# Down-projection of a mixture of experts, split by output columns instead of by hidden rows

### What does this kernel compute?

```
logits = einsum('bsd,de->bse', tensor, Wr) + br
probs = softmax(logits)
topv, topi = top_k(probs, 2)
gate = sum(one_hot(topi, 16) * topv[..., None], axis=-2)
h = relu(einsum('bsd,edh->bseh', tensor, W1) + b1)      # 256 -> 1024
y = einsum('bseh,ehm->bsem', h, W2) + b2                # 1024 -> 256
out = einsum('bse,bsem->bsm', gate, y)
```

### What does the change do?

`down` is split by output columns: column group j computes output columns 64j to 64j+63 over all eight blocks of hidden rows. This takes 32 calls of 64 columns instead of 8 calls of 256. `fold`, `ypart` and their semaphores are gone; DVE copies the result from PSUM to `ysb`, and ACT instead of SP issues the store. The ring has six weight buffers; the two new ones lie over tensors of earlier layers, and `xrow` moves to make room. SP's and PE's loops over experts are written out.

```diff
-RING = 4
+RING = 6
...
-        wexp = sb("wexp", [P, RING, WCOLS])
+        wexp = sb("wexp", [P, 4, WCOLS])
+        ring = [wexp[:, u, :] for u in range(4)]
+        ring += [front[:, (SUBTILES + 2) * DB * SUB:(SUBTILES + 2) * DB * SUB + WCOLS], mid[:, RT * D:RT * D + WCOLS]]
...
-        up_bank, part_bank, y_bank = bank[3], bank[6], bank[0]
+        up_bank, y_bank = bank[3], bank[6]
...
 # SP
+            sp.wait_ge(v_full, VNUM["fc", 1, DB - 1] + 1)
+            load_expert(4)
+            sp.wait_ge(v_full, VNUM["out", 1, DB - 1] + 1)
+            load_expert(5)
...
-            def store_block(i):
-
-                sp.wait_ge(y_ready, i + 2)
-                sp.dma_start(slot_rows[bass.ds(i * SUB, SUB), :].rearrange("t (j c) -> j t c", j=COLS),
-                             ysb[:, bass.ds(i, 1), :].rearrange("p o c -> p (o c)")).then_inc(y_out, 16)
...
+            for e in range(EXPERTS - RING):
+                end = sp.value_load(starts[0:1, e + 1:e + 2], min_val=FEWEST, max_val=SUBTILES)
+                sp.wait_ge(down_done, end + 1)
+                load_expert(RING + e)
...
 # PE
             def down(u):

-                w2 = wexp[:, u, DB * HIDDEN:].rearrange("p (m n) -> p m n", m=HB)
-                for x in range(HB // COLS):
+                w2 = ring[u][:, DB * HIDDEN:].rearrange("p (m n) -> p m n", m=HB)
+                for m in range(HB):
                     for j in range(COLS):
-                        m = j * (HB // COLS) + x
-                        mm = nc.tensor.matmul(part_bank[j * SUB:(j + 1) * SUB, 0:D], hidT[:, m * SUB:(m + 1) * SUB],
-                                              w2[:, m, :], start=x == 0, stop=x == HB // COLS - 1,
-                                              skip_group_check=True)
+                        js = slice(j * DB * SUB, (j + 1) * DB * SUB)
+                        mm = nc.tensor.matmul(y_bank[j * SUB:(j + 1) * SUB, 0:DB * SUB], hidT[:, m * SUB:(m + 1) * SUB],
+                                              w2[:, m, js], start=m == 0, stop=m == HB - 1, skip_group_check=True)
                 mm.then_inc(down_done, 1)

             def step(i, u, following):
...
                     up(following)
-                pe.wait_ge(parts_ready, i + 1)
                 pe.wait_ge(y_ready, i + 1)
-                fold()
                 pe.wait_ge(hid_ready, i + 2)
                 down(u)
...
 # ACT, at the end of an iteration of its loop
-                y_block(i)
-            y_block(end)
+                store_block(i)
+            store_block(end)
...
 # DVE
-            def parts(i):
-
-                dve.wait_ge(down_done, i + 1)
-                dve.wait_ge(folded_y, i + 1)
-                nc.vector.tensor_copy(ypart, part_bank[:, 0:D]).then_inc(parts_ready, 1)
...
+            def y_block(i):
+
+                dve.wait_ge(down_done, i + 2)
+                nc.vector.tensor_copy(ysb[:, bass.ds(i + 1, 1), :].rearrange("p o c -> p (o c)"), y_bank[:, 0:DB * SUB]
+                                      ).then_inc(y_ready, 1)
...
                     .to_broadcast([P, HB, SUB]), ALU.add).then_inc(hid_biased, 1)
-                parts(i)
-            parts(end)
+                y_block(i)
```

More of the change, by code:

```diff
@@ L72, in _columns @@
                     ("tri", P), ("attmask", AW), ("tri16", EXPERTS + 1), ("slots16", RT * EXPERTS),
-                    ("limits", LIMITS), ("iota16", EXPERTS), ("foldm", SUB),
+                    ("limits", LIMITS), ("iota16", EXPERTS),
                     ("iota32", SUB), ("iotas", SUBTILES), ("token", RT), ("chunk", 1)):
@@ L165, in vit_tower_kernel @@
         vec = sb("vec", [P, NVEC])
-        spec = sb("spec", [P, 5 * DB * D])
+        mid = sb("mid", [P, PB * TOKENS + 5 * DB * D])
+        spec = mid[:, PB * TOKENS:]
         specw = spec[:, 0:2 * DB * D].rearrange("p (x k n) -> p x k n", x=2, k=DB)
@@ L193, in vit_tower_kernel @@
         bias = sb("bias", [P, SUBTILES, HB])
-        wexp = sb("wexp", [P, RING, WCOLS])
-        patchm = sb("patchm", [P, PB * TOKENS])
+        wexp = sb("wexp", [P, 4, WCOLS])
+        patchm = mid[:, 0:PB * TOKENS]
+        ring = [wexp[:, u, :] for u in range(4)]
+        ring += [front[:, (SUBTILES + 2) * DB * SUB:(SUBTILES + 2) * DB * SUB + WCOLS], mid[:, RT * D:RT * D + WCOLS]]
         xpatch = patchm[:, :].rearrange("p (k n) -> p k n", k=PB)
@@ L205, in vit_tower_kernel @@
         base = patchm[:, 0:RT * D].rearrange("p (t c) -> p t c", t=RT)
-        xrow = patchm[:, RT * D:2 * RT * D].rearrange("p (t c) -> p t c", t=RT)
         vals = spec[0:AW, 0:len(ATT) * HEADS // 2 * PAIRW].rearrange("p (t a n) -> p t a n", t=len(ATT), n=PAIRW)
@@ L215, in vit_tower_kernel @@
         sqlast = keym[:, 0:DB * TOKENS].rearrange("p (k n) -> p k n", k=DB)
+        xrow = keym[:, 0:RT * D].rearrange("p (t c) -> p t c", t=RT)
         sq = keym[:, :].rearrange("p (h k n) -> p h k n", h=2, k=IB)
@@ L219, in vit_tower_kernel @@
             "p (m e n) -> p m e n", m=DB, e=HPB)
-        turned, biased, hidT, ypart = (keym[:, i * CH:(i + 1) * CH] for i in range(4))
+        turned, biased, hidT = (keym[:, i * CH:(i + 1) * CH] for i in range(3))
         xsT_now, xs_now = (keym[:, 4 * CH + i * DB * SUB:4 * CH + (i + 1) * DB * SUB] for i in range(2))
@@ L351, in vit_tower_kernel @@
         down_done = sem("down_done")
-        parts_clear, parts_ready = sem("parts_clear"), sem("parts_ready")
-        folded_y = sem("folded_y")
         y_ready = sem("y_ready")
@@ L397, in _, with load_expert @@
             sp.dma_start(b1s[:, :, :], b1).then_inc(rest_in, 16)
-            for e in range(RING):
+            def load_expert(e):
+                u = e % RING
+                sp.dma_start(ring[u].rearrange("p (x c) -> p x c", x=PIECES),
+                             experts[e].rearrange("x p c -> p x c")).then_inc(w_in[u], 16)
+            for e in range(4):
                 if e == 1:
                     sp.wait_ge(v_full, VNUM["score", len(UNITS) - 1] + 1)
-                sp.dma_start(wexp[:, e, :].rearrange("p (x c) -> p x c", x=PIECES),
-                             experts[e].rearrange("x p c -> p x c")).then_inc(w_in[e], 16)
-            sp.wait_ge(zeros_ready, 1)
+                load_expert(e)
             sp.dma_start(slot_rows.rearrange("(t p) c -> p t c", p=P),
                          zeros.unsqueeze(1).to_broadcast([P, SLOTS // P, D])).then_inc(zeros_out, 16)
+            sp.wait_ge(v_full, VNUM["fc", 1, DB - 1] + 1)
+            load_expert(4)
+            sp.wait_ge(v_full, VNUM["out", 1, DB - 1] + 1)
+            load_expert(5)
             whole = TOKENS // P
@@ L891, in up @@
             def up(u):
-                w1 = wexp[:, u, 0:DB * HIDDEN].rearrange("p (k n) -> p k n", k=DB)
+                w1 = ring[u][:, 0:DB * HIDDEN].rearrange("p (k n) -> p k n", k=DB)
                 for k in range(DB):
@@ L931, in _ @@
             pe.sem_inc(down_done, 1)
-            pe.sem_inc(folded_y, 1)
             pe.wait_ge(slots_ready, 2)
@@ L937, in expert_end @@
             def expert_end(e):
[L939 to L949, removed]
-                    first, end = end, following_end
[L951 to L961, removed]
+                return pe.value_load(starts[0:1, e + 1:e + 2], min_val=FEWEST, max_val=SUBTILES)
+            first, end = 0, expert_end(0)
+            for e in range(EXPERTS):
+                with pe.Fori(first, end - 1) as i:
+                    step(i, e % RING, e % RING)
+                if e < EXPERTS - 1:
+                    following_end = expert_end(e + 1)
+                    pe.wait_ge(w_in[(e + 1) % RING], 16 * ((e + 1) // RING + 1))
+                    step(end - 1, e % RING, (e + 1) % RING)
+                    first, end = end, following_end
+            step(end - 1, (EXPERTS - 1) % RING, None)
             pe.wait_ge(y_ready, end + 1)
-            fold()
-            pe.wait_ge(y_ready, end + 2)
             pe.wait_ge(picked, 3)
@@ L1107, in _ @@
                 rows("hrow", base, t)
[L1109 to L1113, removed]
             def fetch_rows(s):
@@ L1119, in fetch_rows, with store_block @@
                                      ).then_inc(rows_fetched, 1)
+            def store_block(i):
+                act.wait_ge(y_ready, i + 1)
+                nc.scalar.dma_start(slot_rows[bass.ds(i * SUB, SUB), :].rearrange("t (j c) -> j t c", j=COLS),
+                                    ysb[:, bass.ds(i, 1), :].rearrange("p o c -> p (o c)")).then_inc(y_out, 16)
             act.sem_inc(hid_ready, 1)
-            act.sem_inc(y_ready, 1)
             fetch_rows(0)
@@ L1423, in _ @@
                                            in1=below[:, :], op0=ALU.is_ge, op1=ALU.mult).then_inc(member_ready, 1)
[L1424 to L1428, removed]
             dve.wait_ge(exped, 1)
@@ L1443, in next_rows @@
                 nc.vector.transpose(xsT_now, xs_now).then_inc(xs_ready, 1)
-            def parts(i):
-                dve.wait_ge(down_done, i + 1)
```

(19 more changed lines are left out.)

### What does the profiler show before the change?

The page is one execution under the profiler, slowest core; times in us unless marked ns, Lnnn a source line. Parts: engine busy times, 40 slices in busy tenths (PEclk is TensorE's granted clock), DMA queues, the critical chain, the costliest instruction groups (busy, mean ns, idle before and its releaser), DMA issues.

```text
span 351.6 us, 9144 instructions
## 1 busy us (share of the span) xinstructions
PE 298.0 (85%) x3115; PEld 197.6 (56%) x3116; DVE 188.9 (54%) x461; ACT 127.5 (36%) x372; POOL 112.7 (32%) x124
## 2 busy tenths in 40 slices
PE   4999799999998999999998359989999899957300
PEld 3767586766675677777777335545555455434200
DVE  0202959798874675244414545656676576643440
ACT  1014076697773234144316103334444333332000
POOL 0000214354453002032000177777777720000460
PEclk9999999899999999999996658999999999998755
DMA  7997000000029930000000113998874996971150
GB/s 250 385 406 260 0 0 3 1 0 2 2 59 406 397 110 2 0 0 2 0 0 8 64 27 78 369 358 297 287 240 125 303 327 228 368 278 26 54 153 9
DMA packets 25588, 51.74 MB, mean 147 GB/s; under 512 B 9200, under 2 KB 14222, under 8 KB 25310
## 3 DMA queue, kind: packets, MB, share of 16 engines
q1 hardware_dynamic: 22974, 48.06, 38.5%
q0 software_dynamic: 2592, 3.38, 3.8%
HBM read 46.26 MB, written 5.18 MB: 146 GB/s over the span
## 4 chain that ended last, share of the span: by engine, by line
PE 68%; DVE 10%; DMA 6%; issue 5%; SPq 4%; POOL 3%; ACT 1%; DVEq 0%; ACTq 0%; POOLq 0%
PE bank L548 23%; PE bank L896 11%; PE bank L914 10%; PE bank L662 5%; DMA wexp<-in_experts 4%; PE bank L700 3%; DVE rstd L1165 3%; PE bank L591 3%; SPq L419 2%; PE bank L686 2%; POOL spec L514 2%; PE bank L778 2%; PE bank L659 2%; PE bank L904 2%; PE bank L781 1%
## 5 line engine op out<-in xcount | busy, mean ns | idle before, releaser
L496 POOL DMA_INDIRECT front<-x_rows,source x66 | 63.4, 961 | 52.8 <-DVEq L1417 33.0
L896 PE MATMUL bank<-wexp,keym 128*32 128x256 f32 x832 | 57.9, 397 | 13.2 <-issue 5.0
L914 PE MATMUL bank<-wexp,keym 128*32 128x256 f32 x832 | 56.8, 390 | 0.0
L896 PEld LDWEIGHTS bank<-wexp,keym 128*32 128x32 f32 x832 | 24.6, 112 | 38.9 <-issue 21.6
L548 PE MATMUL bank<-flows,front 128*128 128x296 f32 x144 | 38.9, 416 | 2.4 <-DVE rot L1208 1.1
L1131 ACT ACTIVATE keym<-keym 128x256 f32<-128x256 f32 x52 | 21.7, 417 | 49.3 <-DVE keym L1464 45.2
L548 PEld LDWEIGHTS bank<-flows,front 128*128 128x128 f32 x144 | 26.8, 190 | 12.4 <-DVE rot L1208 1.6
L1443 DVE STREAM_TRANSPOSE keym<-keym 128x64 f32<-128x64 f32 x53 | 13.0, 245 | 38.1 <-PE bank L896 30.6
L914 PEld LDWEIGHTS bank<-wexp,keym 128*32 128x32 f32 x832 | 23.5, 111 | 9.6 <-issue 0.8
L465 POOL TENSOR_TENSOR patchm<-patchm,rden 111x444 f32<-111x444 f32 (+1 forms) x24 | 20.2, 843 | 23.7 <-DVE rden L1249 23.6
L1464 DVE TENSOR_TENSOR keym<-keym,bias 128x256 f32<-128x256 f32 x52 | 22.1, 425 | 7.4
(11 more groups left out here) (178 smaller groups left out, 469.6 us busy)
## 6 DMA issues: line engine op xcount, KB each, us to landing
wexp<-in_experts SPq DMA_DIRECT2D x16, 2048.0 KB
slot_rows<-zerot SPq DMA_DIRECT2D x1, 2176.0 KB, 24.2
patchm<-in_patches SPq DMA_DIRECT2D x2, 888.0 KB, 9.3
slot_rows<-flows SPq DMA_DIRECT2D x53, 32.0 KB
front<-x_rows,source POOLq DMA_INDIRECT x66, 4.0
front<-in_inproj_w SPq DMA_DIRECT2D x1, 1024.0 KB
front<-in_conv_w SPq DMA_DIRECT2D x1, 1024.0 KB
spec<-in_spec_c SPq DMA_DIRECT2D x3, 256.0 KB, 4.0
```

The costliest lines, as they stand in the source:

```text
L496: nc.gpsimd.indirect_dma_start(out=xs[:, n, :], out_offset=None, in_=x_chunks, in_offset=bass.IndirectOffsetOnAxis(source[:, n:n + 1], 0)) ...
L896: mm = nc.tensor.matmul(up_bank[j * SUB:(j + 1) * SUB, 0:CH], xsT_now[:, k * SUB:(k + 1) * SUB], w1[:, k, j * CH:(j + 1) * CH], start=k == ...
L914: mm = nc.tensor.matmul(part_bank[j * SUB:(j + 1) * SUB, 0:D], hidT[:, m * SUB:(m + 1) * SUB], w2[:, m, :], start=x == 0, stop=x == HB // ...
```

### What were the times without the change?

| what | value |
|---|---|
| time, median of 3 runs | 351.68 us (351.35 to 352.97) |
| time of the profiled execution | 353.47 us |
| span of the profiled execution | 351.6 us |
| busy share PE / DVE / ACT / POOL | 85% / 54% / 36% / 32% |
| up, L896, 832 passes | 57.9 us busy |
| down, L914, 832 passes | 56.8 us busy |
| fold, L904, 424 passes | 16.8 us busy |
| DVE copy of the partial sums, L1449, x53 | 22.1 us busy, 417 ns each |
| ACT copy of the folded result, L1112, 128x64, x53 | 223 ns each |
| DVE transpose of a block's rows, L1443, 128x64, x53 | 245 ns each |
| first up of the loop | starts at 207.44, takes 1.97 us at granted clock 0.50 |
| a wait for weights late in the loop | 12.74 us on the chain that ended last, from 304.17 |

### What did the forecast say?

It took a ring of DVE and PE to bind the loop, now taking turns at 3.45 us a block. First transpose 209.7, 51 periods 176, last block 3, tail 26 give 414, up to 2 less: 412 us, range 388 to 440.

### Faster or slower?

New time over old: 1.231, so slower.

The kernel after takes 434.06 us (median of 4, 432.24 to 439.65), the kernel before 351.94 us beside it: ratio 1.231, 95% interval 1.223 to 1.239. It is 82 us slower. The profiled execution took 432.24 us and spans 430.4 us.

What follows compares the result with a forecast made beforehand.

Steps and rivals of the forecast that it cites:

- DVE waits for down(i) before it transposes up(i+1), so the period becomes a sum of 3.2 to 3.6 us: Expert loop: DVE's wait and copy precede the transpose PE needs; period goes from 1.88 to say 3.45 us.
- The reason given, that there is one up bank: Expert loop: with one up bank, PE stands still until DVE's transpose; transpose's end to start of down is 1.15 us.
- 64 passes at 20 ns each: Down-projection: about 1.45 us to its last result at the short passes' 20 ns, or 1.07 if pass count is free.
- 51 periods are 176 us: Expert loop, first transpose to last: 51 block periods of say 3.45 us take 176 us.
- The start: Beginning of the expert loop: the first transpose comes at 209.7 us.
- the last block: End of the expert loop: the last block takes 3 us, putting the last result at 388 us.
- the tail: From the loop's last result to the kernel's end: stays 26 us.
- Waits for weights vanish: Expert loop: no more waits for weights, since an expert now lasts over 10 us.
- The clock should hold: PE in the loop: full clock holds at 55% busy; at half clock each period would grow by nearly 2 us.
- Removing the fold helps: Expert loop: removing the fold's eight short passes, hidden behind the up-projection, helps; no size given.
- the ring of the kernel before: Expert loop before the change: a ring of DVE and PE binds it, 1.88 us a block.

### Why was the prediction right, and which terms were off?

**Main cause.** The kernel became 82 us slower (351.9 to 434.1, ratio 1.231) because DVE now ends each iteration by waiting for `down` of the same block. It must pass this wait before it transposes the next block's up-projection. That transpose leads to the next `down` on two paths of equal length: through another `up` on PE, which needs the only up bank, and through the bias and the ReLU of the transposed block. So transpose, bias, ReLU, `down` and copy follow one another, where they overlapped with those of the neighbouring block: the period of a block rose from 1.88 to 3.56 us in quiet stretches, that is in blocks after POOL's last gather of rows and without a gap in a product. Two runs show the cause from both sides. With the copy alone put one block later in the kernel after, the time fell from 434 to 379.5 us; with the copy alone put into the block's own iteration in the kernel before, with nothing else changed, it rose from 354 to 413 us. The 51 periods from the first block to the last say the same without what varies ahead of the loop: 193.8 us and 136.4, 112.1 and 171.2.

**Second cause.** The split makes four times as many passes for the same columns. Ratios to the kernel before, for both factors (the two kernels with 16 passes and no fold leave the four partial sums unadded, so their output isn't the layer's):

| | copy one block later | copy in the own iteration |
|---|---|---|
| `down` in 16 passes of 256 columns, no fold | 1.005 | 1.202 |
| `down` in 64 passes of 64 columns | 1.060 (rolled, 4 buffers), 1.065 (written out, 6 buffers) | 1.230 (rolled, 4 buffers), 1.231 (the kernel after) |

The order costs 0.197 of the time before with 16 passes and about 0.17 with 64, that is 60 to 70 us. The 64 passes cost 0.055 (some 20 us) where PE is nearly saturated, and 0.029 (some 10 us by the ratios) where it stands for much of each block anyhow. Where their price lies is seen in the kernel with the copy one block later, after the gathers: from the first pass of `down` to the next `up` it takes 1.24 to 1.30 us in the middle of an expert, against 0.88 to 0.89 in the kernel before, though both products are busy for about 1.1 us. Where PE also loads the next expert's end it takes 1.75 to 1.81 against 1.26, and in the block behind that load 0.99 against 0.88. The 20 us are an average of 0.38 us for each of the 52 blocks.

**"DVE waits for down(i) before it transposes up(i+1), so the period becomes a sum of 3.2 to 3.6 us."** Right, link by link: 1.24 us from the transpose's end to the start of `down` (forecast 1.15), 1.26 from there to the copy (forecast 1.22 to 1.60, with a release of 0.15 for which no row was given; from the last pass shown to the copy it was 0.16), 0.64 from the start of the copy to that of the large transpose (forecast 0.4), 0.41 for it. Two terms were off and cancelled. The copy takes 0.22 us, but 0.25 us of DVE's issue time follow it, at the turn of its loop. And `down` wasn't as slow as feared. The reason given, that there is one up bank, is half of it: the bias and the ReLU of the same block fill the 1.24 us as fully as `up` does (transpose's end 301.12, ReLU's end 302.22, `up`'s end 302.24), so they would hold `down` with a second up bank too.

**"64 passes at 20 ns each."** A step mis-sized both ways. In quiet stretches the 64 passes started (1.10 - 0.22)/63 = 14 ns apart and were busy no longer than the 16 long ones. The 20 ns came from short passes at half clock, a poor model. The Trainium skill, page "TensorE: Matmul & The Clock Gate", section "Wait — 56ns, not 53.3ns?", has a floor of about 25 ns from start to start however short a product is; this trace has 14 ns with four column groups, so the measurement decides. By that floor `down` alone would be an estimated 1.6 us; its result was copied 1.26 us after its first start. Elsewhere, though, 64 passes are done later than their records show: while POOL gathered rows, the copy began 0.33 us later after `down` than with 16 passes.

**"51 periods are 176 us."** The step that failed in size: they took 193.8 us. 5 us of the 18 missing are a quiet period of 3.56 instead of 3.45. The other 12.5 us are blocks that weren't quiet: the first eight took 8 us more than eight quiet ones (three at 1.2 GHz, 4.9 to 5.0 us each; one held up by a gap of 1.87 us within `down`), ten at 3.88 us while POOL gathered rows took 3.3 more, and one late gap about 1. I had priced 51 blocks by one quiet block. Most of this is the 64 passes again: in the kernel after with 16 passes the 51 periods took 182.8 us, 11 less, with only the first two blocks over 3.6 us. The start (207.6 for 209.7), the last block (3 us) and the tail (26 us) came as forecast. So the time, 434 us, lies near the upper end of 388 to 440, and the point, 412, was 22 low.

**"Waits for weights vanish."** PE has no wait for a weight transfer in the list of the loop's waits. But that is due to the slow pace and not to the two more buffers: with four buffers and rolled loops it has none either, and the ratio is 1.230.

**"The clock should hold."** It did from 231 us to the end of the loop: 1.00 from 300 to 310 us with PE busy 60%. Before that it was 0.50 for the first two blocks and once more from 227.6 to 230.8 us; PE had been busy for 1.34 of the 4 us from 223 to 227. At half clock a block took 4.9 to 5.0 us, 1.4 more than a quiet one, where the forecast had nearly 2. The Trainium skill, page "TensorE: Matmul & The Clock Gate", section "What's actually happening", says that "the default state is throttled, and activity releases the throttle"; the trace agrees for the start, where the first `up` after a pause took 1.94 us at 0.50 and a later one 1.07 at 1.00.

**"Removing the fold helps."** It didn't measurably. With the copy one block later, as before, no fold, and 16 passes, the ratio is 1.005. The fold lay beside the ring that sets the pace and not on it: in the trace before, `down` at 263.81 follows ACT's ReLU, which ends at 263.35 + 0.42 = 263.77, and the fold had been issued ahead of it, at 263.62. So the ring of the kernel before isn't one of DVE and PE alone either; it too runs through ACT.

**What stays open.** Why 64 passes delay what follows. There are two delays. While POOL gathers rows, `down` itself is done late: in the kernel with the copy one block later PE, ACT and DVE go on together, 0.7 to 0.8 us after its last pass shown. After the last gather it is done in time (DVE's copy follows 0.16 us after the last pass shown), and PE alone is late with its next product. Not isolated is whether the gathers cause the first, as weight transfers and other things also change with time, and nothing in the traces shows what holds PE in the second. Also open is why the kernel after with 16 passes has a period of 3.53 us and the kernel before with the serial copy 3.33: 0.1 of the 0.2 us lie before `down` starts and 0.1 between its start and the copy.

### What carries over to other kernels?

In a loop over several in-order engines, write for each wait which block's work it waits for. A consumer moved from the block before to the block's own iteration adds no instruction and no busy time, and here it cost 60 to 70 us, some three times what the 64 passes did. If an engine both drains a product and feeds the next one, the drain belongs one block later, or behind the feeding. And before a stage is removed to save work, see whether it lies on the ring that sets the pace: the fold did not.

### What did the runs show of the hardware that I had not expected?

- A product of 64 short passes with a weight load each is busy about as long as one of 16 long passes (1.10 us against 1.07), at 14 ns a pass over four column groups. But the next product starts 0.89 us after the first of 16 long passes and only 1.24 to 1.30 us after the first of 64 short ones (both in the middle of an expert, the latter with the copy one block later, after the gathers): busy time hides the difference.
- What waits for the result of the 64 passes starts 0.16 us after the last pass shown in a quiet stretch, at either pace; while POOL gathers rows it is 0.41 us, and 0.7 to 0.8 us with the copy one block later. With 16 passes in the kernel after the copy starts 1.23 to 1.25 us after `down` starts in both stretches.
- Writing out 16 experts' loops on PE and SP, together with six buffers for four, made no measurable difference: ratios 1.060 and 1.065, and 1.230 and 1.231.
- DVE needs 0.25 us of issue time between a short copy at the end of its loop and the first operation of the next iteration; a copy of 0.42 us hides all but 0.04 of it.
